# Attention columns of one-head graph layers: from transposes and products on TensorE to row sums on VectorE

**Profiler page.** One profiled execution on the slowest core, in us unless ns is written; L12 is line 12 of the kernel. 1 busy time (PEld: TensorE's weight loads), 2 busy tenths in 40 slices (PEclk: granted clock), 3 DMA queues, 4 the chain that ended last, 5 costly groups with the idle time before them and its releaser, 6 DMA issues. The chain is left out here.

```text
span 2168.6 us, 26981 instructions
## 1 busy us (share of the span) xinstructions
PE 1692.8 (78%) x9628; PEld 1590.9 (73%) x9628; DVE 1280.9 (59%) x2451; ACT 937.9 (43%) x1614; POOL 387.6 (18%) x468
## 2 busy tenths in 40 slices
PE   7788488876699746998989258899967889479962
PEld 6778488876598745777777257899967889379961
DVE  6887457378642544778778564561465476553355
ACT  6677326353233324666666212323226355233311
POOL 0000021330113330000000231210302240233310
PEclk9999679798698867999999678995967999689985
DMA  5100220100201026989999511124231100212100
GB/s 163 30 15 1 72 66 1 48 22 22 60 1 59 16 104 220 327 310 318 318 321 318 161 33 33 34 73 119 75 112 49 44 30 9 83 48 59 48 1 36
DMA packets 97364, 209.24 MB, mean 96 GB/s; under 512 B 29893, under 2 KB 44411, under 8 KB 97232
## 3 DMA queue, kind: packets, MB, share of 16 engines
q1 hardware_dynamic: 85622, 180.98, 25.6%
q0 software_dynamic: 7200, 21.07, 3.0%
q10 hardware_dynamic: 4410, 5.47, 0.8%
HBM read 182.87 MB, written 24.60 MB: 96 GB/s over the span
## 5 line engine op out<-in xcount | busy, mean ns | idle before, releaser
L1120 PE MATMUL bank<-Wh,xTh 128*125 128x384 f32 x660 | 225.0, 341 | 1.3 <-DVE xTl L611 1.3
L1120 PE MATMUL bank<-Wh,xTl 128*125 128x384 f32 x660 | 223.6, 339 | 0.0
L1120 PE MATMUL bank<-Wl,xTh 128*125 128x384 f32 x660 | 223.5, 339 | 0.0
L1312 PE MATMUL bank<-h_full,P_full 125*125 125x194 f32 x1000 | 180.3, 342 | 38.9 <-DVE P_full L1282 11.3
L321 PE MATMUL bank<-bc 125*125 125x313 bf16 (+1 forms) x1200 | 176.8, 309 | 41.4 <-DVE bc L366 28.9
L1312 PEld LDWEIGHTS bank<-h_full,P_full 125*125 125x125 f32 x1000 | 173.8, 197 | 45.6 <-issue 21.7
L321 PEld LDWEIGHTS bank<-bc 125*125 125x125 bf16 x1200 | 166.0, 143 | 51.8 <-DVE bc L366 32.2
L1074 DVE CUSTOM_DVE_ANT_0 tmp<-mask,bc 125x625 f32<-125x625 bf16 x125 | 116.6, 933 | 102.5 <-POOL bc L1051 54.6
L909 POOL TENSOR_TENSOR Wl<-Wraw,Wh 128x768 fp32r<-128x768 f32 x66 | 127.6, 1956 | 210.7 <-ACT Wh L891 176.6
L1051 POOL PARTITION_BROADCAST bc<-rows x75 | 83.0, 1107 | 381.0 <-ACT rows L1023 136.5
L797 PEld LDWEIGHTS bank<-att,tmp 128*128 128x128 f32 x720 | 135.4, 290 | 10.3 <-ACT tmp L853 10.3
(11 more groups left out here) (433 smaller groups left out, 4163.0 us busy)
## 6 DMA issues: line engine op xcount, KB each, us to landing
Wraw<-in_L_gnn_W_dram SPq DMA_DIRECT2D x102, 384.0 KB, 3.8
Wraw<-in_L_ffn_up_w_dram SPq DMA_DIRECT2D x82, 384.0 KB, 4.5
Wraw<-in_L_ffn_down_w_dram SPq DMA_DIRECT2D x60, 512.0 KB, 5.6
bc<-in_L_ffn_down_w_dram SPq DMA_DIRECT2D x42, 512.0 KB, 5.4
bc<-in_L_ffn_up_w_dram SPq DMA_DIRECT2D x54, 384.0 KB, 4.6
mask<-mask_by_type SPq DMA_DIRECT2D x9, 762.9 KB
tokens_by_expert<-Pl SPq DMA_DIRECT2D x1, 6528.0 KB, 25.1
tmp<-tokens_by_expert POOLq DMA_DIRECT2D x17, 384.0 KB, 4.9
```

Source lines behind the costliest of these rows:

```text
L1120: m = pe.matmul(ps[0:Q, 0:HD], s_[:, k, t * Q:(t + 1) * Q], m_[:, k * D + hf * HD:k * D + (hf + 1) * HD], start=k == 0 and n == 0, stop=k ...
L1312: m = pe.matmul(banks[d][0:Q, 0:l.C + 2], prow(Pfull, s)[:, d * Q:(d + 1) * Q], hfull[0:Q, c:c + l.C + 2], start=s == 0, stop=s == T - 1)
```

**Starting point.**

| what | value |
|---|---|
| median of three executions | 2169.58 us |
| profiled execution | 2170.38 us, span 2168.6 us |
| TensorE matmul busy (PE) | 1692.8 us, 78% of the span |
| VectorE busy (DVE) | 1280.9 us, 59% |
| ScalarE busy (ACT) | 937.9 us, 43% |
| GpSimd busy (POOL) | 387.6 us, 18% |
| L797, column products, 720 matmul instructions | 132.5 us |
| L786, transposes of W blocks, 360 | 70.2 us |
| L1074, maxima on VectorE, 125 | 116.6 us |
| mean granted TensorE clock | 0.86 of full speed |

**Reference program.**

```python
h = x @ W                     # (625, 768) @ (768, 768)
a_s = h @ att_src             # (625,)
a_d = h @ att_dst
e = jax.nn.leaky_relu(a_s[src] + a_d[dst], NEG_SLOPE)
m = jax.ops.segment_max(e, dst, num_segments=num_nodes)
e = jnp.exp(e - m[dst])
denom = jax.ops.segment_sum(e, dst, num_segments=num_nodes)
alpha = e / denom[dst]
out = jax.ops.segment_sum(alpha[:, None] * h[src], dst, num_segments=num_nodes) + bias
```

**Modification.** The columns of layers 2, 3 and 6 are computed by VectorE. The attention vectors are loaded as rows broadcast to 128 partitions, and each column of a block is one multiply-and-sum over 768 elements (`tensor_tensor_reduce`), 12 for layer 2, 12 for layer 3 and 36 for layer 6. Those of layer 2 run in layer 1 and those of layer 3 in layer 2, after the subtractions that follow the nodes' transposes and in front of `max_dve`; those of layer 6 run at the start of layer 5, interleaved with that layer's own columns. The blocks of W for them are loaded into `Wraw` there. ScalarE's splitting of W in layers 2 and 3 now stands in front of the nodes' transposes as a whole, and the column-wise loads of these attention vectors are gone.

```diff
+            if l.i == 5:
+                load_rows(sp, L[6])
                 for r in range(l.R):
-                    load_q(l, r)
+                    for k in range(K):
+                        load_q(l, r, [k])
+                        load_q(L[6], r, [k])
...
+                    if l.i in (1, 2):
+                        load_rows(sp, L[l.i + 1])
+                        load_q(L[l.i + 1], 0)
...
+        def load_rows(sp, l):
+            if l.i == 6:
+                sp.wait_ge(*agg_end(L[4], 0))
+            elif l.i == 3:
+                sp.wait_ge(*wqr.after(("w", 2, 0, K - 1)))
+            for which, name in enumerate(ROWS[l.i]):
+                src = I[name] if l.i < 6 else I[name].rearrange("j a -> (j a)")
+                sp.dma_start(att_row(l, which), src.partition_broadcast(128)).then_inc(*rows_in.at(l.i, 16))
...
-        early = {6: {(5, 0): (0, 1, 2)}}
...
+        early = {2: 0, 3: 2 * K, 6: 0}
...
+        def wq_rows_dve(v, l, r, ks):
+            junk_ = (rows if l.i == 6 else tmp)[:, 0:D]
+            for k in ks:
+                wait_raw(v, ("q", l.i, r, k))
+                v.wait_ge(*rows_in.after(l.i))
+                if r == 0 and k == 0:
+                    v.wait_ge(*(done.after(("f2", "logits")) if l.i == 6 else done.after(("f0", "o", T - 1, 1)) if l.i == 3
+                                else done.after(("wqp", 1, 0, K - 1))))
+                for which in range(2):
+                    c = early[l.i] + (r * K + k) * 2 + which
+                    if (r, k, which) > (0, 0, 0):
+                        n = (r * K + k) * 2 + which - 1
+                        v.wait_ge(*wqr.after(("w", l.i, n // 2 // K, n // 2 % K) if n % 2 else ("w0", l.i, n // 2)))
+                    m = v.tensor_tensor_reduce(out=junk_, in0=raw(("q", l.i, r, k))[:, 0, :], in1=att_row(l, which), scale=1.0,
+                                               scalar=0.0, op0=ALU.mult, op1=ALU.add, accum_out=W1[:, c:c + 1])
+                    if which == 0:
+                        m.then_inc(*wqr.at(("w0", l.i, r * K + k)))
+                    else:
+                        m.then_inc(*raw_reader(("q", l.i, r, k), wqr, ("w", l.i, r, k)))
...
+                    if l.i in (1, 2):
+                        v.wait_ge(*wqr.after(("w", l.i + 1, 0, K - 1)))
...
-                for z, rz in early_at(l, r):
-                    wq_pe(pe, z, rz)
...
-                for z, rz in early_at(l, r):
-                    wq_act(a, z, rz, lambda: [])
...
-            if l.att is None or l.i == 6:
+            if l.att is None or l.i in early:
                 split_act(a, l, 0)
-            if l.turn in turn_norm and l.att is None:
+            if l.turn in turn_norm and (l.att is None or l.i in early):
                 norm_act(a, l.turn)
...
-            if l.att is not None:
+            if l.i == 5:
+                for k in range(K + 2):
+                    if k < K:
+                        wq_rows_dve(v, L[6], 0, [k])
+                    if k == K - 1:
+                        norm_apply_dve(v, l.turn, turn_norm[l.turn][1])
+                    if k > 1:
+                        wq_dve(v, l, 0, [k - 2])
+            elif l.att is not None:
                 wq_dve(v, l, 0, range(K // 2))
...
                 for r in range(1, l.R):
-                    wq_dve(v, l, r)
+                    for k in range(K):
+                        wq_dve(v, l, r, [k])
+                        if l.i == 5:
+                            wq_rows_dve(v, L[6], r, [k])
             turn_dve(v, l.turn, xT_free[l.turn])
+            if l.i in (1, 2):
+                wq_rows_dve(v, L[l.i + 1], 0, range(K))
```

More of the change, by code:

```diff
@@ L118, in build @@
         hh = sb("hh", [128, 3880], F32R)
+        with nc.sbuf_tensor("att_rows_h", [128, 3880], F32) as arow_h:
+            pass
         hl = sb("hl", [128, 3880], F32R)
@@ L122, in build @@
         Ph = sb("Ph", [128, T * N], F32R)
+        with nc.sbuf_tensor("att_rows_p", [128, T * N], F32) as arow_p:
+            pass
         Pl = sb("Pl", [128, T * N], F32R)
@@ L525, in params_sp @@
                             f = e
-            for i, (a, b) in ((2, ("L1_gnn_att_src1", "L1_gnn_att_dst1")), (3, ("L1_gnn_att_src2", "L1_gnn_att_dst2"))):
-                for which, name in enumerate((a, b)):
-                    p(att[:, i, :, which:which + 1], I[name].rearrange("(j p a) -> p j a", p=128, a=1))
             for which, name in enumerate(("L3_gnn_k1", "L3_gnn_q1")):
                 p(att[:, 4, :, which * 4:which * 4 + 4], I[name].rearrange("(j p) a -> p j a", p=128))
-            for which, name in enumerate(("L3_gnn_k2", "L3_gnn_q2")):
-                p(att[:, 5, :, which:which + 1], I[name].rearrange("(j p) a -> p j a", p=128))
             p(b1c[:, 0:3], I["L1_ffn_b1"].rearrange("(j p) -> p j", p=128))
@@ L626, in build @@
         wqa = sig("WT_ready")
-        wqr = sig("Wq_ready")
+        wqr = sig("Wq_columns")
+        wqh = sig("Wq_high")
         whi = sig("W_high")
@@ L687, in gnn_sp @@
                 sp.wait_ge(*f1l.after(len(CHUNKS) - 1))
-            if l.R > 1 and l.i not in early:
+            if l.i == 5:
+                load_rows(sp, L[6])
                 for r in range(l.R):
-                    load_q(l, r)
+                    for k in range(K):
+                        load_q(l, r, [k])
+                        load_q(L[6], r, [k])
             def load_mask(r):
@@ L711, in gnn_sp @@
                     load_raw(sp, ("w", l.i, r, k), [(lambda v: v[:, 0, :], w_src(l, r, k))])
-                if r > 0:
-                    for z, rz in early_at(l, r):
-                        load_q(z, rz)
                 if r == 0:
@@ L717, in gnn_sp, with att_row @@
                     if l.R > 1:
-                        q = [(z, rz, k) for z, rz in early_at(l, 0) for k in range(K)]
-                        for z, rz, k in q[:4]:
-                            load_q(z, rz, [k])
                         load_mask(1)
-                        for z, rz, k in q[4:6]:
-                            load_q(z, rz, [k])
                         load_mask(2)
-                        for z, rz, k in q[6:]:
-                            load_q(z, rz, [k])
                     elif l.i > 0 and l.att is not None:
                         load_mask(0)
+                    if l.i in (1, 2):
+                        load_rows(sp, L[l.i + 1])
+                        load_q(L[l.i + 1], 0)
                 else:
                     load_counts(r)
+        def att_row(l, which):
+            buf, at = (arow_h, 3 * D) if l.i == 6 else (arow_p, D)
+            return buf[:, at + which * D:at + (which + 1) * D]
+        ROWS = {2: ("L1_gnn_att_src1", "L1_gnn_att_dst1"), 3: ("L1_gnn_att_src2", "L1_gnn_att_dst2"), 6: ("L3_gnn_k2", "L3_gnn_q2")}
+        rows_in = sig("att_rows_loaded")
+        def load_rows(sp, l):
[6 more added lines that the diff above has]
+                sp.dma_start(att_row(l, which), src.partition_broadcast(128)).then_inc(*rows_in.at(l.i, 16))
         def load_bias(sp, key, name):
@@ L766, in ct_free @@
             return [pl_after((l.i - 1, REL - 1, L[l.i - 1].H - 1, T - 1))]
-        early = {6: {(5, 0): (0, 1, 2)}}
-        def early_at(l, r):
-            return [(L[i], rz) for i, at in early.items() for rz in at.get((l.i, r), ())]
+        early = {2: 0, 3: 2 * K, 6: 0}
         def wq_pe(pe, l, r):
@@ L806, in wt_buf @@
         def wt_buf(l, r, k, b):
-            if l.i not in early:
-                return tmp[:, ((r * K + k) % 3 * 2 + b) * HD:][:, 0:HD]
-            return tmp[:, 640 + ((r * K + k) % 2 * 2 + b) * HD:][:, 0:HD]
+            return tmp[:, ((r * K + k) % 3 * 2 + b) * HD:][:, 0:HD]
         def wt_free(l, r, k):
-            n = r * K + k - (3 if l.i not in early else 2)
+            n = r * K + k - 3
             return [done.after(("wqp", l.i) + divmod(n, K))] if n >= 0 else []
         def wq_cols(buf, l, r, k):
-            if l.H == 1:
-                c = (r * K + k) * 2
-                return (W1h if buf is hl else W1l)[:, c:c + 2].unsqueeze(1)
             c = (r * K + k) * 128
@@ L836, in high @@
                 a.wait_ge(*done.after(("wqp", l.i, r, k)))
[L837 to L842, removed]
                 if r == 0 and k == 0 and l.H > 1:
@@ L845, in high @@
                 a.activation(wq_cols(hl, l, r, k), wq_bank(l, r, k), ACT.Copy).then_inc(
-                    *wqr.at(("h", l.i, r, k)))
+                    *wqh.at(("h", l.i, r, k)))
             for k in range(K + 2):
@@ L856, in wq_act @@
                     high(k - 2)
-                if k == K // 2 + 1 and r == 0 and l.i not in early and l.turn in turn_norm:
+                if k == K // 2 + 1 and r == 0 and l.turn in turn_norm:
                     norm_act(a, l.turn)
@@ L860, in wq_act, with early_cols @@
                     split_act(a, l, 0, [k])
+        def early_cols(l):
+            return slice(early[l.i], early[l.i] + l.R * K * 2)
         def wq_split_act(a, l):
```

(38 more changed lines are left out.)

**Effect.** Change in run time: +2.1%.

The changed kernel takes 2215.84 us (median of four executions, 2209.24 to 2220.16) against 2173.36 us for the kernel before in the same comparison: ratio 1.0212, 95% interval 1.0166 to 1.0259. The interval lies wholly above 1, so the changed kernel is slower, by about 2%: the two medians are 42.5 us apart, and 46.6 us if the 25 later executions of the kernel before (2169.24 us) are taken. The forecast was 2135 us.

The account below looks back on a forecast made before the run. TensorE was called busiest, but each layer was judged by which wait ends last. The terms -19 - 11 + 11 - 23 + 7 = -35 us gave 2135 us, range 2116 to 2157.

Parts of the forecast that it names:

- the price of layer 5's column stage: Layer 5, 1453.35 to 1515.08: layer 6's 36 reductions (37 us) move into mostly idle VectorE time; estimated plus 7 us.
- the strongest way to the other side: Layer 5's column stage stretched some 35 us, layers 1 and 2 maxima 10 us later each; near 2175 us, no own chance.
- a late start of 8 us: Layer 5's column stage: VectorE, which alone frees the four slots for 36 weight tiles, starts about 8 us late; plus 7 us.
- The gain behind the maxima: Layer 5: VectorE's 20.5 us wait for layer 6's column products goes, masks no longer queue behind weight loads; minus 23 us.
- The price of the reductions: VectorE, layers 1 and 2, ahead of the maxima: 1.03 us per 768-wide reduction with accumulator read, 12.4 us for twelve.
- Layer 1: Twelve reductions ahead of the maxima, with VectorE idle time assumed as in layer 2 (6.93 us): loses about 5.5 us.
- Layer 2: Node transposes begin near 563 instead of 573.68, minus 11 us; reductions ahead of the maxima lose about 5.5 us.
- Layer 3: Attention columns leave TensorE (649.65 to 670.28), where transposes of nodes ready around 651 stood behind them; about 19 us go.
- layer 6's part: Both in layer 5: minus 23 us behind its maxima, plus 7 us in its column stage.

**Why the prediction was wrong.**

**The main cause.** The change is slower because its order of VectorE's instructions closes a loop in layer 5's column stage, the stretch from the first transpose of W to the first of the nodes' transposes. There VectorE now also computes layer 6's columns, two reductions for each block of W, and subtracts to get the low part of layer 5's. The blocks of both layers pass in turn through four buffer slots. In the second and third relation VectorE first subtracts for layer 5's block n, which needs TensorE's product of that block, and only then reduces layer 6's block n and so frees its slot. The DMA queue issues loads in one fixed order, so layer 5's block n+2 is loaded only after layer 6's block n+1, which needs the slot of block n-1 of layer 6, and VectorE frees that behind the subtraction of block n-1. And TensorE transposes block n+2 before it multiplies block n. So subtraction, two reductions, load, transposes, product and ScalarE's copy follow one another for each block. In the trace the subtractions lie 10.2 to 10.6 us apart, while TensorE idles 6.3 to 6.7 us six times, and the waits of the DMA queue are VectorE's reductions for 79.2 of 87 us. The stage took 121.2 us in place of 61.7 us. With the same work and the reductions run two blocks ahead of the subtractions it took 79.3 us, and the kernel 2159.15 us, 0.4% under the kernel before (ratio 0.9959), in place of 2.1% over it. With the reductions moved only one place ahead it took 85.7 us and the kernel 2172.06 us.

**The step that failed** is the price of layer 5's column stage: the prediction let the 36 reductions of layer 6 stretch it by 7 us. It measured 59.5 us. The prediction named the right parts, shared slots that VectorE frees and in-order subtractions, and gave them as the strongest way to the other side, with 35 us and an end near 2175 us, still 41 us under the measured time; but it priced them as a late start of 8 us and not as a loop. It never wrote down, for one block, who waits for whom until the chain comes back to its start. The runs split the 59.5 us: 41.9 us are the loop (121.2 less 79.3), and 17.6 us remain with the same work in the better order (79.3 less 61.7). Of these, 7.1 us are TensorE's busy time, which rose from 60.5 to 67.6 us in the stage, at granted clocks of 0.57 and 0.53; the rest is mostly TensorE's waits for loads, 8.8 us at the start of the first relation and 3.6 us at the starts of the other two, less 1.5 us that it waited before.

**A term that was missing.** After that stage layer 5's maxima started another 11.0 us later (36.3 us behind the nodes' transposes, 25.3 us before). The blocks of layer 5's linear product are loaded by the same queue behind the last block for layer 6 and behind the first mask and counts. ScalarE's timeline in the changed kernel shows it:

```profile
1588.23 2.66 ACT L916 ACTIVATE Wh<-Wraw 128x768 fp32r<-128x768 f32 x3 [12.07 <-DMA Wraw<-in_L_gnn_W_dram]
```

ScalarE copies the attention row, which GpSimd then broadcasts for the maxima, only behind its splitting of six such blocks: 27.2 us behind the nodes' transposes in place of 15.4 us. With the reductions two blocks ahead the maxima started 26.2 us behind the nodes' transposes, so this loss too belongs to the queue that VectorE held up.

**The gain behind the maxima** was right in its main part. The forecast took 23 us off there. VectorE's wait of 20.5 us for layer 6's products on TensorE is gone: from the last maximum to the next transposes 23.7 us passed before and 3.1 us now. The further 2.5 us for masks that no longer queue behind weight loads were not there: VectorE waited 21.2 us for the masks before and 21.3 us after.

**The price of the reductions** was close. Estimated were 1.03 us each and 12.4 us for twelve; one takes 0.96 us for 768 elements and 0.08 us for the accumulator, with gaps twelve took 14.2 us in layer 1 and 13.0 us in layer 2. In layer 1 four took 1.26 to 1.40 us while GpSimd was broadcasting. Layer 1 lost 5.9 us, close to the 5.5 us estimated.

**Layer 2** won 8.9 us up to its nodes' transposes, against 11 us estimated, and lost 2.5 us of them up to the transposes after the maxima, against 5.5 us.

**Layer 3** had the gain of 19 us at the start of the nodes' transposes (19.1 us, counted from layer 2's transposes after the maxima), and lost 9.8 us of it right behind, for which the forecast had no term. VectorE's five clamps of the nodes, 768 wide, took this before the change:

```profile
650.39 2.43 DVE L1400 TENSOR_SCALAR tok<-tok 125x768 f32<-125x768 f32 x5
```

and this after it, beside GpSimd's splitting of W, with ScalarE's splitting in front of its copies of the nodes:

```profile
652.63 8.90 DVE L1427 TENSOR_SCALAR tok<-tok 125x768 f32<-125x768 f32 x5
...
652.74 10.45 POOL L934 TENSOR_TENSOR Wl<-Wraw,Wh 128x768 fp32r<-128x768 f32 x5
...
660.00 0.84 ACT L916 ACTIVATE Wh<-Wraw 128x768 fp32r<-128x768 f32 x1 [1.09 <-DMA Wraw<-in_L_gnn_W_dram]
660.75 1.58 ACT L600 ACTIVATE xTh<-bank 128x375 fp32r<-128x375 f32 x4
```

The clamps and the splitting begin within 0.11 us of each other. The Trainium skill, page "SBUF — State Buffer", section "Who interferes with whom", says that VectorE in a two-port mode, which tensor_scalar can enter, and GpSimd exclude each other on their shared ports for a whole instruction. The trace fits that, though it does not show the mode: a clamp took 0.49 us nearly alone (2.43 us for five, the splitting starting in their last 0.83 us) and 1.78 us beside the splitting (8.90 us for five).

TensorE's timeline of the nodes' transposes in the changed kernel shows what it waited for:

```profile
655.32 1.51 PE L591 MATMUL bank<-ident,tok 125*128 125x125 f32 x6 [1.21 <-DVE tok L1427]
657.40 1.51 PE L591 MATMUL bank<-ident,tok 125*128 125x125 f32 x6 [0.57 <-DVE tok L1427]
...
663.83 1.48 PE L591 MATMUL bank<-ident,tok 125*128 125x125 f32 x6 [2.82 <-DVE xTl L610]
```

Of the 9.8 us, 2.4 are its waits for the clamps and 2.8 its wait for VectorE's low parts of the turned nodes. A further 0.7 us is a longer wait behind the transposes. The other 4.0 us are the same work done more slowly: the 30 transposes took 6.84 us in place of 4.91, and the first half of the attention row 4.87 in place of 2.82, at granted clocks of 0.59 and 0.54 in these stretches, where they were 0.68 and 1.00. How much of the 2.8 us goes back to the clamps and how much to ScalarE's wait for the sixth block of W was not tried apart.

**In sum.** With the change for layers 2 and 3 alone the kernel took 2159.28 us, 10 us under the kernel before; forecast were 19 us for these layers, and layer 3's 9.8 us are the main part of the difference. For layer 6's part the forecast was -16 us (-23 and +7); in the two traces it is about +54 us: +59.5 in the column stage, +11.0 up to the maxima, +0.1 in them, -20.6 behind them, and +3.8 in the rest of the kernel.

**What to carry to other kernels.**

When work moves to an idle engine and shares buffers, queues or an in-order instruction stream with what it left, write down the cycle for one block: who frees the slot, what stands in front of that instruction on its engine, what stands in front of the load in the queue, and whether the chain comes back to itself. Its length is then the block's period, however idle all the engines in it are; here 2.1 us of work on VectorE and 3.9 us on TensorE made 10.3 us. The cure here was distance in the order (two blocks), with the same work on every engine; it is worth trying before the amount of work is blamed.

**What was not expected of the hardware.**

Five VectorE clamps of 125x768 float32 took 2.43 us nearly alone and 8.90 us beside GpSimd's subtractions, 3.7 times as long.

Work taken off TensorE did not come back whole: in layer 3 the transposes and products that followed ran at granted clocks of 0.59 and 0.54 in place of 0.68 and 1.00, and 4.0 us of the 19 us went that way.
